# A last layer one round later, a transposed up product, values in quadrants, and four engine orders in a four-layer graph network

## What was changed

1. Layer four becomes stream D, one round behind B. B now ends with `gated`; D begins with `turn3` in the next round. D has copies of its own of what B would overwrite: `adjC`, a second load of adj, and `xgT`. The stream takes banks 4 to 7 in turn with B.
2. `up` is made transposed: the weights are the stationary side and the tokens the moving one, so hidden units lie on partitions. b1 is then a bias of ACT's relu. The steps `turn_h` and the DVE statistics of the hidden tile go. In their place ACT makes the high half from SBUF (`hid_hi`) and DVE the low half (`hid_lo`); ACT squares (`sq`), POOL adds the four squares (`sqsum`), PE sums over partitions with four one-column matmuls (`stat`); the mean comes out of `down`, whose W2 has two columns of ones more (258 columns); ACT and POOL finish the inverse root (`mean_h`), and DVE scales a tile at a time (`evict`).
3. `pv` makes two tiles in one call, and every second head pair sends its output to the other half of the partitions, so that four different 64x64 quadrants follow each other. W_out's rows are swapped to match.
4. Each engine has an order of its own (`PE_ORDER`, `ACT_ORDER`, `DVE_ORDER`, `POOL_ORDER`); the banks follow PE's.
5. Smaller: the mask of the attention is applied with one DVE instruction instead of two, the bias of a pair of tiles comes from one 512-column matmul instead of two of 256, several buffers share space (`adjB` holds the mean matrix, `meanT` the transposed G), and the loop has 12 turns instead of 13, with one more round written out ahead of it; the last round holds stream D of the last group alone.

```diff
-    ("A", "k", 1), ("B", "graph_a", 0), ("C", "scale3", 0), ("B", "turn1", 0), ("A", "mask", 0), ("B", "turn1", 1),
+PE_ORDER = [
+    ("A", "k", 1), ("A", "k", 2), ("A", "k", 3), ("D", "turn3", 0), ("A", "v", 0), ("B", "turn1", 0),
...
+ORDERS = {"pe": PE_ORDER, "act": ACT_ORDER, "dve": DVE_ORDER, "pool": POOL_ORDER}
+SCHEDULE = PE_ORDER
...
             body(2, 1, 0, None)
-            with eng.Fori(1, GRP - 2) as g:
+            body(3, 2, 1, 0)
+            with eng.Fori(2, GRP - 2) as g:
                 body(g + 2, g + 1, g, g - 1)
...
+            def last(d):
+
+                sp.wait_ge(*count("sT_ready", d, 1, 1))
+                for h in range(2):
+                    sp.dma_start(adjC[h * N:(h + 1) * N, :, h * N:(h + 1) * N], adj_h[d, h]).then_inc(SEM["adjC_in"], 16)
...
+            def sqsum(g, i):
+
+                pool.wait_ge(*count("sq_ready", g, i + 1))
+                if i > 1:
+                    pool.wait_ge(*count("sqsum", g, i - 1))
+                pool.tensor_tensor(r[:, 0, :], r[:, 0, :], r[:, i, :], ALU.add).then_inc(SEM["sqsum"], 1)
...
             def up(g, i):
-                copy_out(g, "up", i, r[:, i, :], "relu_ready", ACT.Relu)
...
+                copy_out(g, "up", i, r[:, i, :], "relu_ready", ACT.Relu, bias=b1c[:, i:i + 1])
+
+            def hid_hi(g, i):
+                act.wait_ge(*count("relu_ready", g, i + 1))
+                act.activation(hT[0][:, i, :], r[:, i, :], ACT.Copy).then_inc(SEM["hT_hi"], 1)
+
+            def sq(g, i):
+
+                act.wait_ge(*count("hT_lo", g, i + 1))
+                act.activation(r[:, i, :], r[:, i, :], ACT.Square).then_inc(SEM["sq_ready"], 1)
...
-            def up(g, i):
-                dve.wait_ge(*count("relu_ready", g, i + 1))
-                norm(g, 4, r, i, i + 1)
...
+            def hid_lo(g, i):
+
+                dve.wait_ge(*count("hT_hi", g, i + 1))
+                dve.tensor_tensor(hT[1][:, i, :], r[:, i, :], hT[0][:, i, :].bitcast(F32),
+                                  ALU.subtract).then_inc(SEM["hT_lo"], 1)
...
+                                    rows, to = slice(e * N, (e + 1) * N), (e + odd) % 2
+                                    ins[odd] = pe.matmul(bank_of("oT", i + odd)[to * N:(to + 1) * N, col:col + N],
+                                                         v[rows, i + k, gr, p, :], pT[rows, k, p, gr * N:(gr + 1) * N],
+                                                         start=True, stop=True, skip_group_check=True)
...
-                now_full(product(dst[:, :], [(tile_of(spT, c, i), chunk(w1, c)) for c in range(C)], (0, HID),
+                now_full(product(dst[:, :], [(chunk(w1, c, slice(i * P, (i + 1) * P)), chunk(spT, c)) for c in range(C)],
                                  [count("spread_lo", g, c + 1) for c in range(C)]), "up", i)
...
-                "turn_h": lambda g, i: turned("turn_h", g, i, r, "relu_ready", T),
-                "down": down, "hyper": hyper,
+                "down": down, "stat": stat, "hyper": hyper,
```

More of the change, by code:

```diff
@@ L63 @@
          "split": [], "split_low": [], "mask": [], "shift": [], "soft": [], "gate": [],
-         "gated": [], "norm0": [], "scale0": [], "scale1": [], "scale3": []}
-BANK = {}
-PER_BANK = [0] * 8
+         "gated": [], "norm0": [], "scale0": [], "scale1": [], "scale3": [],
+         "hid_hi": [], "hid_lo": [], "sq": [], "sqsum": [], "mean_h": [], "evict": []}
+OFFSET = {"N": 0, "A": 1, "B": 2, "D": 3}
+SEQ = [[] for _ in range(8)]
+PLACE = {}
 _turn = {True: 0, False: 4}
-_order = []
 for _s, _n, _i in SCHEDULE:
     for _f in FILLS.get(_n, [_n]):
[L71 to L85, removed]
+        _half = _s in "NA"
+        PLACE[(_f, _i)] = (_turn[_half], len(SEQ[_turn[_half]]))
+        SEQ[_turn[_half]].append((_f, _i, OFFSET[_s]))
+        _turn[_half] = (_turn[_half] + 1) % 4 + (0 if _half else 4)
 READ_OUT = {
-    "mixmat": "mm_ready", "q": "q_ready", "k": "k_ready", "v": "v_ready", "pT": "pT_ready", "oT": "oT_lo",
+    "mixmat": "mix_ready", "q": "q_ready", "k": "k_ready", "v": "v_ready", "pT": "pT_ready", "oT": "oT_lo",
     "out0": "sum0_ready", "turn1": "turn1_lo", "agg": "agg_lo", "mean": "sum1_ready", "ht": "ht_ready",
     "cnt": "dsum", "sym": "g_ready", "meanT": "meanT_ready", "gT": "gT_ready", "spread": "spread_lo",
-    "up": "relu_ready", "turn_h": "hT_lo", "down": "down_ready", "hyper": "sum2_ready", "turn3": "turn3_lo",
+    "up": "relu_ready", "stat": "msq_ready", "down": "down_ready", "hyper": "sum2_ready", "turn3": "turn3_lo",
     "qk": "qk_tanh", "sim": "sim_ready", "turn_s": "sT_ready", "agg3": "agg3_lo", "out3": "sum3_ready",
@@ L303, in rounds, with run @@
             body(None, None, None, GRP - 1)
-        def run(steps, n, a, b, c):
-            group = {"N": n, "A": a, "B": b, "C": c}
-            for stream, name, i in SCHEDULE:
+        def run(order, steps, n, a, b, d):
+            group = {"N": n, "A": a, "B": b, "D": d}
+            for stream, name, i in order:
                 if group[stream] is not None and name in steps:
@@ L563, in _ @@
             }
-            rounds(act, lambda n, a, b, c: run(steps, n, a, b, c))
+            rounds(act, lambda n, a, b, d: run(ACT_ORDER, steps, n, a, b, d))
         @block.vector
@@ L865, in _ @@
                 "mask": mask, "mixmat": mixmat, "shift": shift, "soft": soft, "pv": pv, "norm0": norm0,
-                "graph_a": graph_a, "graph_b": graph_b, "graph_c": graph_c, "mean": mean, "up": up, "down": down, "hyper": hyper,
+                "graph_a": graph_a, "graph_b": graph_b, "graph_c": graph_c, "mean": mean, "hyper": hyper,
+                "hid_lo": hid_lo, "stat": stat, "evict": evict,
                 "qk": qk, "sim": simi, "out3": out3, "gated": gated,
@@ L879, in _, with product @@
             pe.wait_ge(setup_dve, 2)
-            def product(out_ap, pairs, bias=None, ready=()):
-                if bias is not None:
-                    pe.matmul(out_ap, ones3[0:96, :], bias3[:, bias[0]:bias[1]], start=True, stop=False)
+            def product(out_ap, pairs, ready=(), fresh=True, last=True):
                 for j, (l, rr) in enumerate(pairs):
@@ L942, in score @@
                 pe.wait_ge(*count("k_ready", g, HP))
-                pe.wait_ge(*emptied("s_odd", i, g))
+                pe.wait_ge(*count("mask_rows", g, 2))
+                for half in ("s_even", "s_odd"):
+                    pe.wait_ge(*emptied(half, i, g))
+                    apart(pe, g)
                 dst = [bank_of("s_even", i), bank_of("s_odd", i)]
@@ L988, in two_tiles, with both @@
+                for odd in range(2):
+                    now_full(ins[odd], "oT", i + odd)
+            def both(dst, lo):
+                pe.matmul(dst[:, :], ones3[0:96, :], bias3[:, lo:lo + D].rearrange("p (a d) -> p a d", a=1)
+                          .broadcast_to([96, 2, D]), start=True, stop=False, skip_group_check=True)
             def two_tiles(name, i, pairs_of, bias=None, ready=()):
                 dst = bank_of(name, i)
+                if bias is not None:
+                    both(dst, bias)
@@ L1155, in _ @@
             }
-            rounds(pe, lambda n, a, b, c: run(steps, n, a, b, c))
+            rounds(pe, lambda n, a, b, d: run(PE_ORDER, steps, n, a, b, d))
 def kernel(**inputs):
```

256 lines of the change are left out of this document (158 added, 98 removed), and 46 rows, old and new, of tables (ACT_ORDER, DVE_ORDER, PE_ORDER, POOL_ORDER).

## What the kernel has to compute

```python
x = _layernorm(x + _L0_gnn_ref(...))  # attention, 8 heads of 64: softmax(QK)*.33 + .33*adj + .33*exp(-adj), then V, W_out
x = _layernorm(x + _L1_gnn_ref(...))  # relu([x, (adj/deg) @ x] @ W.T)
x = _layernorm(x + _L2_gnn_ref(...))  # G (ln(relu(G x W1.T + b1)) W2.T) + b2 + x, with G from adj != 0; hidden 512
x = _layernorm(x + _L3_gnn_ref(...))  # xg = x*sigmoid(deg*Wd+bd); QK = sigmoid(xg Wqk); scores QK QK.T * adj, normalised; out Wl + xg Wr, relu
```

## Baseline

| | |
|---|---|
| median of 3 runs | 1324.53 us (1323.3 to 1326.96) |
| the profiled execution | 1325.2 us, its span 1323.4 us, mean granted PE clock 0.982 |
| busy shares of the span | PE 94%, DVE 73%, ACT 42%, POOL 38% |
| chain that ended last | PE 72%, DVE 17%, issue 6%, ACT 3% |
| rounds of the loop | start 78.25 us apart |

### One profiled run, no edit

One profiled execution on the slowest core, in us unless ns is written; L12 is line 12 of the kernel. 1 busy time (PEld: TensorE's weight loads), 2 busy tenths in 40 slices (PEclk: granted clock), 3 DMA queues, 4 the chain that ended last, 5 costly groups with the idle time before them and its releaser, 6 DMA issues.

```text
span 1323.4 us, 30705 instructions
## 1 busy us (share of the span) xinstructions
PE 1238.9 (94%) x11728; PEld 1073.7 (81%) x11728; DVE 962.0 (73%) x2115; ACT 551.2 (42%) x1058; POOL 504.5 (38%) x633
## 2 busy tenths in 40 slices
PE   5799999999999999999999999999999999999786
PEld 4688888788888888888788888878888887888665
DVE  5787776778767677776777777677876767787653
ACT  3335343543535344353444435354353435435221
POOL 2326252442624335262433525244262524425130
PEclk9799999999999999999999999999999999999897
DMA  6000101001010100101010010100101010010000
GB/s 204 21 21 17 42 2 41 16 20 36 0 54 2 40 16 20 36 0 44 12 40 16 20 36 0 40 16 20 36 16 40 0 40 20 0 37 2 21 1 16
DMA packets 43874, 34.93 MB, mean 26 GB/s; under 512 B 19320, under 2 KB 38718, under 8 KB 43839
## 3 DMA queue, kind: packets, MB, share of 16 engines
q1 hardware_dynamic: 43112, 34.04, 8.2%
q10 hardware_dynamic: 726, 0.40, 0.2%
HBM read 26.05 MB, written 8.39 MB: 26 GB/s over the span
## 4 chain that ended last, share of the span: by engine, by line
PE 72%; DVE 17%; issue 6%; ACT 3%; DMA 1%; POOL 0%; DVEq 0%; SPq 0%; POOLq 0%
PE bank L890 16%; PE bank L892 15%; PE bank L891 15%; PE bank L1066 6%; DVE x L680 5%; PE bank L1010 3%; PE bank L983 3%; PE bank L958 3%; DVE hT_lo L604 2%; PE bank L1124 2%; PE bank L886 2%; DVE yw L832 2%; DVE stats L669 1%; PE bank L948 1%; PE bank L1039 1%
## 5 line engine op out<-in xcount | busy, mean ns | idle before, releaser
L410 POOL TENSOR_SCALAR var<-mv 128x2 f32<-128x2 f32 (+1 forms) x192 | 43.4, 226 | 665.5 <-DVE mv L673 665.5
L680 DVE TENSOR_SCALAR x<-x,mv,rstd 128x256 f32<-128x256 f32 x256 | 158.3, 665 | 11.0 <-POOL rstd L413 11.0
L413 POOL TENSOR_TENSOR rstd<-var,negh 128x2 f32<-128x2 f32 (+1 forms) x192 | 130.4, 679 | 16.0
L502 ACT ACTIVATE qT<-bank 128x512 f32<-128x512 f32 x64 | 38.4, 600 | 217.9 <-PE bank L892 217.9
L604 DVE TENSOR_TENSOR hT_lo<-bank,hT_hi 128x512 fp32r<-128x512 f32 x160 | 105.3, 684 | 31.0 <-ACT hT_hi L502 30.7
L502 ACT ACTIVATE hT_hi<-bank 128x512 fp32r<-128x512 f32 x160 | 89.1, 604 | 52.8 <-PE bank L1066 46.0
L514 ACT ACTIVATE v<-bank 64x256 f32<-64x256 f32 x256 | 97.2, 380 | 17.5 <-PE bank L892 14.5
L669 DVE BATCH_NORM_STATS2 stats<-x 128x6 f32<-128x256 f32 x256 | 96.4, 419 | 4.4
L519 ACT ACTIVATE prob<-prob 128x512 f32<-128x512 f32 x64 | 40.5, 633 | 124.3 <-DVE prob L714 124.3
L525 ACT ACTIVATE oT_hi<-bank 128x512 fp32r<-128x512 f32 x64 | 38.2, 597 | 116.3 <-PE bank L983 116.3
L669 DVE BATCH_NORM_STATS2 stats<-r 128x6 f32<-128x512 f32 x64 | 44.4, 694 | 57.3 <-ACT r L502 57.3
(11 more groups left out here) (206 smaller groups left out, 3864.1 us busy)
## 6 DMA issues: line engine op xcount, KB each, us to landing
xTin<-in_x_t SPq DMA_DIRECT2D x32, 256.0 KB, 2.8
xin<-in_x SPq DMA_DIRECT2D x16, 512.0 KB, 3.7
out_x<-x SPq DMA_DIRECT2D x32, 256.0 KB, 2.2
adjA<-in_adj SPq DMA_DIRECT2D x16, 128.0 KB, 2.5
adjB<-in_adj SPq DMA_DIRECT2D x32, 64.0 KB, 3.0
r<-in_wqkv SPq DMA_DIRECT2D x2, 512.0 KB, 8.9
x<-in_wqkv SPq DMA_DIRECT2D x1, 512.0 KB, 10.4
x<-in_w_out SPq DMA_DIRECT2D x1, 512.0 KB, 10.7
```

The lines of the kernel that those rows point to most:

```text
L413: pool.tensor_tensor(rstd[layer][:, lo:hi], var[layer][:, lo:hi], negh[:, lo:hi], ALU.pow).then_inc(SEM[f"rstd{n}"], 1)
L502: act.activation(dst, src[:, :], func, **kw).then_inc(SEM[ready], 1)
L680: ins = dve.tensor_scalar(x[:, t, :], x[:, t, :], mv[layer][:, t, 0:1], rstd[layer][:, t:t + 1], ALU.subtract, ALU.mult)
```

## On the chip

Change in run time: -7.6%.

The changed kernel takes **1225.32 us** (median of 4 runs, 1224.47 to 1225.89) where the kernel before takes 1325.27: a ratio of 0.9244, 95% interval 0.9229 to 0.9258. The forecast was 1226 in a range from 1203 to 1265. The profiled execution has a span of 1223.7.

The account below looks back on a forecast made before the run. PE was taken to set the round: 78.25 us less 4.7 of PE work and 2.8 of old waits, plus 1.0 of new, gives 71.7; 13 such rounds plus edges give a span of 1224, so 1226 us, range 1203 to 1265.

Parts of the forecast that it names:

- PE terms: PE work per round: `up` 0.94, `turn_h` 2.42 and `pv` 1.84 less, `stat` 0.44 and `down` 0.04 more; together 4.7 less.
- `stat`: Four one-column matmuls added on PE, priced between 0.25 and 0.6 us a round, taken as 0.44.
- 1.0 a round of new waiting: PE waits from the new orders: 0.4 at the round's end, 0.4 at `pv`, 0.2 elsewhere; between 0 and 4.
- the round's end: PE's `turn3` waiting for DVE's gated x, a scaling held beside POOL's `gate`: 0 to 0.8 us, taken as 0.4.
- the rival without new waits: No new wait at all in the loop: 13 us less and edges 5 shorter, 1208 us; chance 0.18.
- The floor: A round of the loop without any wait on PE would be 70.7 us.
- Edges: Outside the full rounds: set-up 76.4 us, first B round 63, round without N 66, last two 54 and 32.6.
- So PE sets the round: In the kernel before, PE, busy 75.94 of a 78.25 us round at clock 1.00, bounds the loop.
- As much waiting as today: 2.8 to 4 us of waiting a round, at the round's end or `pv`: 1249 to 1265 us; chance 0.21.
- `hid_lo` held by POOL: DVE's low half held 1.2 us each for two of four, so `down` waits 1.9: 1251 us; chance 0.06.
- `pv` with half the gain: The values product on PE saves 0.92 us a round less: 1241 us; chance 0.05.
- The slower one: POOL's queue 7 us late, PE stands 6 before `turn3`, clock costs 3.9 more: 1350 us; chance 0.04.

Follow-up runs that it names:

- undone, 0.9: Changed kernel with one more 512-column bf16 matmul of zeros in front of each of the four `up` products: 1240.42 us, rounds 0.9 longer.
- undone, 1.8: Changed kernel with `pv` writing to the two diagonal quadrants again and W_out's rows in old order, banks still alternating: 1251.69 us, rounds 1.8 longer.
- the run with a longer gate: Changed kernel with POOL's first gate instruction done two times more, 3.8 us: 1242.91 us, rounds 0.8 longer.
- the quadrants alone: Kernel before with only the changed kernel's four-quadrant `pv` and swapped W_out rows, everything else as it was: 1326.49 us, ratio 1.0034.
- the arithmetic in the old order: Changed kernel's arithmetic with one list for all engines following the kernel before, last layer in the same round as layers two and three: 1536.02 us.
- PE's order alone: Changed kernel with PE's order and the later last layer kept, but ACT, DVE and POOL following PE's order as one list: 1323.83 us.
- the run above: Changed kernel with the hidden tile's low half reading the PSUM bank of `up` instead of the SBUF copy, without relu and bias there: 1225.78 us.
- late POOL: Changed kernel with POOL's first gate instruction done six times more, 11.4 us: 1383.61 us, ratio 1.0438.

## Afterwards

### Why the prediction was right, and where its reason was not

**PE terms.** `up` fell by 4 x 0.25 = 1.0 a round (forecast 0.94; undone, 0.9), `pv` by 1.82 (1.84; undone, 1.8), `turn_h` is gone. `stat` is the term that was mis-sized: 0.81 against 0.44. I had taken a price between a bf16 column (0.06 a call) and an f32 transpose (0.15), but such a call is two instructions of 0.10 each; even my upper end of 0.6 was short. It stood in the rows before: `score` and `pv`, whose 64 instructions I had called 64 calls, are 32 calls each, in f32. The sums with 64 hold, since 64 was counted on both sides.

**Waits.** I took 1.0 a round of new waiting; none is shown. At the round's end the chain went as worked out: the two scalings beside POOL's `gate` last 2.60, and `turn3` starts without a wait.

```profile
630.98 2.60 DVE L771 TENSOR_SCALAR x<-x,mv,rstd 128x256 f32<-128x256 f32 x2
...
640.12 0.60 PE L1121 MATMUL bank<-ident,yw 128*128 128x128 f32 x4
```

So the rival without new waits was right in its condition and wrong in its time. The floor is not 70.7 but 71.4: 0.37 of the difference is `stat`, and some 0.3 I can't put on one step; a first matmul behind a semaphore still starts its successor later than 0.23 where no wait is shown (0.33 from `q`(0) on, though PE waits for nothing there), which I had priced at nothing. Forecast 73.5 - 2.8 + 1.0 = 71.7, measured 71.4: two errors of opposite sign. In the sum the same happens again: the loop is 3.7 us shorter than forecast and the stretch ahead of it 3.6 longer (below), so that 1226 against 1225.32 is luck as to the last few us.

**Other engines.** DVE 54.5 a round (54.5 forecast), ACT 36.4 (37.6), POOL 36.1 to 36.5 (36): covered, as the run with a longer gate shows. The slack on POOL's queue is 3.0 where I had added up 5.

**Edges.** By the starts of `graph_a` the first round of layers two and three took 62.5 (63), the 13 full ones 928.4 (932.1), the round without N 67.1 (66), the rest 85.7 (54 + 32.6). What is ahead of the first is 80.0 by this mark; I had cut the old set-up at 76.4, and PE now has more steps in front of its first `graph_a`.

**Where the reason failed.** "So PE sets the round" is half true of the kernel before. PE was busy in 75.94 of 78.25 there, but DVE's chain to the gated x ended level with it, so that 1.84 us less of PE gave nothing. I added the terms of the arithmetic as if each were worth its size by itself (4.7) and put 1.8 a round on the orders. The runs show that the parts don't add: the quadrants alone gain nothing, the arithmetic in the old order loses 13 a round, and with PE's order alone it comes out where the kernel before was. The whole 4.7 depends on the four orders, which keep some 6 us a round, waiting and the slower clock behind it, from coming back, not 1.8. The forecast stood because I had compared the margins in the orders as they are; its account of which part earns the time was wrong.

**The rivals.** As much waiting as today: not here, though one list in place of four brings it. `hid_lo` held by POOL: the mechanism is there (below), but ACT's pace covers it; on DVE it costs 0.4 a call, on PE nothing. `pv` with half the gain: no. By the Trainium skill's floor of 25 ns between starts ("TensorE: Matmul & The Clock Gate", "Wait — 56ns, not 53.3ns?") it would by estimate have been 1.6 for 64 instructions; the trace shows 1.10, 17 ns an instruction on average. The slower one: its size was about right, 9.7 a round for 11.4 us of delay; its place was not. By its own terms it would be slower than before from a hole of about 4 us on, not 5: 13 x (4 - 0.4 + 3.9) = 98.

### What to carry to other kernels

An engine that is busy for 97% of a round can still be level with a chain on another engine; take some of its work away in one experiment before you add up savings. When arithmetic is moved onto more engines, the chain grows, and the gain exists only if each engine's queue has other work to do ahead of what is late: look for a ready step that stands behind one that waits (`graph_a` on DVE was worth 52 us by its place alone). Once the busy engine shows no wait in a round, small prices count in full; and count instructions, not calls.

### What the hardware showed that I had not expected

**DVE beside POOL.** Two of the four `hid_lo` of a round, with two SBUF operands, are drawn out beside POOL's softmax; the other two, with POOL idle for nearly all of their time, are not. The view of the line (count, shortest, median and longest in ns, first and last start) for the first, for the first two, and for the last of them; then POOL in order of time:

```profile
L887 DVE TENSOR_TENSOR hT_lo<-r,hT_hi x1: 1549/1549/1549, 605.9 to 605.9; 128x512 fp32r<-128x512 f32 x1
...
L887 DVE TENSOR_TENSOR hT_lo<-r,hT_hi x2: 1549/1666/1783, 605.9 to 607.4; 128x512 fp32r<-128x512 f32 x2
...
L887 DVE TENSOR_TENSOR hT_lo<-r,hT_hi x1: 693/693/693, 611.1 to 611.1; 128x512 fp32r<-128x512 f32 x1
```

```profile
605.90 1.04 POOL L529 TENSOR_TENSOR prob<-prob,srec 128x512 f32<-128x512 f32 x1
607.02 1.63 POOL L534 TENSOR_TENSOR prob<-prob,mix 128x512 f32<-128x512 f32 x1
```

The first ends at 607.5 and the second at 609.2, each some 0.55 behind the end of the POOL instruction beside it (606.94 and 608.65). POOL pays too: 1.63, where the same instruction at the same place takes 1.30 once the low half reads one operand from PSUM (the run above), and all 64 low halves take 0.69:

```profile
606.88 1.30 POOL L534 TENSOR_TENSOR prob<-prob,mix 128x512 f32<-128x512 f32 x1
```

The Trainium skill ("GPSIMD Engine Reference", "8. Key points") names contention with DVE instructions that have two SBUF inputs; the trace agrees, and puts 1.11 against 0.69 on it here.

**The clock behind a hole.** The same wait in the same run can go either way. With the quadrants alone PE waits 1.81 to 1.83 us for `turn3` in 13 rounds of the loop: behind five of these the clock falls, behind eight it stays at 1.00 (the two stages shown there). With one list PE waits 2.96 for `graph_a`; here are the four microseconds behind two such waits, the first with the fall, the second without:

```profile
698.39:702.39 4.00, 4.00 (x24) 3.10 (x25) 3.74 (x7) 2.06 (x4) 2.86 (x2) 0.63 0.00 0
776.20:780.20 4.00, 4.00 (x32) 3.33 (x33) 3.93 (x11) 3.32 (x8) 2.87 (x2) 1.00 0.00 0
```

Behind each of the 14 waits of 7.1 to 7.3 (late POOL) it fell, in the one shown to 0.50 for the next 5.1 us, the lower of the two levels, 1.2 GHz. The clock had been at 1.00 before all of these waits. So the length of a hole by itself does not tell whether the clock falls behind it; my prediction had taken it for a matter of length. What decides it no run here shows.
